# A mixed-expert and attention kernel on one core: cross queries moved without DRAM, side products in other banks, and zero matmuls in the tail

## The diff under test

1. **Cross queries.** qc_scr, `send_cross` and the semaphore qc_out go. `load_cross` moves the parts from q_parts straight into Qs, nine DMAs per unit (three parts i, three blocks j, each 64 KB from 128 partitions to 8), each part as soon as it is there. For unit 3 the last is issued by ACT (`act_move:3.2.2`).
2. **Banks.** `norm_T` for (2,3), (3,1), (3,2) and (3,3) goes to bank 0 and `query:3` to bank 1, instead of 7.
3. **MLP of unit 2** (the third): both halves of `mlp_up:2` stand ahead of `stats:3.3`; before, one half stood ahead of `norm_T:3.3` and one behind it.
4. **Zero matmuls.** Ten warm runs, 23 matmuls, stand behind the last self attention, where one with one matmul stood. Further ahead, 7.9 and 7.5 become 3.7, 5.7 and 1.1.
5. **Order.** The whole ORDER is a new one: `bias:0` stands earlier, `fold:1` ahead of `stats:1.1`, `load_queries:3.0` behind `load_cross:0`, `load_gelu:0` ahead of `keep:cross.3.1`, and most exps and weighs of the middle in other places. UNITS goes from 4 to 5.

```diff
-UNITS = 4
+UNITS = 5
 ORDER = """
...
-keep:cross.3.1 values_T:cross.3.1 add_bias:mlp.2 heads_T:cross.3 load_gelu:0 project:cross.3 stats:3.3 norm_T:3.2
-mlp_up:2.0 apply:3.3 norm_T:3.3 mlp_up:2.1 add_bias:mlp.3 mlp_up:3.0 mlp_up:3.1 mlp_down:2 mlp_down:3
+load_gelu:0 weigh:cross.3.1.0.1 keep:cross.3.1 values_T:cross.3.1 add_bias:mlp.2 norm_T:3.2 warm:7.2 heads_T:cross.3
+warm:7.2 project:cross.3 mlp_up:2.0 mlp_up:2.1 stats:3.3 apply:3.3 warm:7.3 norm_T:3.3 add_bias:mlp.3 warm:7.2
+mlp_up:3.0 mlp_up:3.1 mlp_down:2 mlp_down:3
 """
...
+        def cross_rows(u, j, i):
+            block = NPART * D * j
+            return Qs[u][block + i:block + NPART * D:NPART, :, :]
...
+        NORM_BANK = {(0, 0): SIDE[0], (0, 1): SIDE[1], (2, 3): MAX0, (3, 1): MAX0, (3, 2): MAX0, (3, 3): MAX0}
+        QUERY_BANK = [MISC] * (NU - 1) + [MAX0 + 1]
...
-            def send_cross(u):
-                sp.wait_ge(q_split, Q_SPLITS[("query", u)] + 1)
-                sp.dma_start(qc_scr[u].rearrange("i p n -> p i n"), q_parts[:, :, 0:TU]).then_inc(qc_out, 16)
             def load_cross(u):
+                turn = Q_SPLITS[("query", u)]
                 sp.wait_ge(exp_raw, group_scored(("self", u, NG - 1)))
-                sp.wait_ge(qc_out, 16 * QC_WRITES[u])
-                for j in range(NPART):
-                    sp.dma_start(Qs[u][NPART * D * j:NPART * D * (j + 1), :, :].rearrange("p h n -> p (h n)"),
-                                 qc_scr[u].rearrange("i (d h) n -> d i (h n)", d=D)).then_inc(qc_in[u], 16)
+                for i, (signal, n) in enumerate(((q_hi, turn + 1), (qf_ready, turn), (q_split, turn + 1))):
+                    sp.wait_ge(signal, n)
+                    for j in range(NPART):
+                        if (u, i, j) not in ACT_MOVES:
+                            sp.dma_start(cross_rows(u, j, i), q_parts[:, i, 0:TU]).then_inc(qc_in[u], 16)
...
-                    act.wait_ge(qc_out, 16 * QC_WRITES[previous[1]])
+                    act.wait_ge(qc_in[previous[1]], 16 * NPART * NPART)
...
-                    pe.wait_ge(qc_in[u], 16 * NPART)
+                    pe.wait_ge(qc_in[u], 16 * NPART * NPART)
```

More of the change, by code:

```diff
@@ L90 @@
-cross_max:1.2 cross_max:1.3 max_split:cross.1.0 exp:self.2.1.3.0 weigh:self.2.1.0.1 heads_T:cross.0
-weigh:self.2.1.1.0 max:58 exp:self.2.1.3.1 project:cross.0 max:59 exp:self.3.0.0.0 weigh:self.2.1.1.1
-weigh:self.2.1.2.0 exp:self.3.0.0.1 stats:3.0 apply:3.0 weigh:self.2.1.2.1 exp:self.3.0.1.0 weigh:self.2.1.3.0
-norm_T:3.0 max:60 exp:self.3.0.1.1 max_T:cross.1.0 max:61 weigh:self.2.1.3.1 exp:self.3.0.2.0 max:62 max:63
-mlp_up:0.0 rows:cross.1.0 mlp_up:0.1 keep:self.2.1 max_split:self.3.1 max_T:self.3.1 exp:self.3.0.2.1
@@ L105 @@
-heads_T:self.3 project:self.3 rows:cross.2.0 apply:3.1 stats:2.3 exp:cross.2.1.0.1 warm:7.1 apply:2.3
-add_bias:cross.3 norm_T:3.1 weigh:cross.2.1.0.0 weigh:cross.2.1.0.1 keep:cross.2.1 norm_T:2.3 query:3 send_cross:3
-add_bias:mlp.1 exp:cross.2.0.0.0 values_T:cross.2.1 weigh:cross.2.0.0.0 exp:cross.2.0.0.1 weigh:cross.2.0.0.1
-load_cross:3 keep:cross.2.0 values_T:cross.2.0 mlp_up:1.0 mlp_up:1.1 cross_max:3.0 cross_max:3.1 cross_max:3.2
-cross_max:3.3 max_split:cross.3.0 max_T:cross.3.0 rows:cross.3.0 load_exp:1 mlp_down:1 exp:cross.3.0.0.0
@@ L110 @@
[L110 to L113 removed]
+scores:0 hidden_x:0.0 hidden_x:0.1 scores_norm:0 bias:0 hidden_x:0.2 scores_T:0 scores:1 evidence:0 bias:1
@@ new lines @@
+weigh:cross.2.0.0.1 warm:7.2 norm_T:2.3 keep:cross.2.0 warm:7.2 query:3 add_bias:mlp.1 load_cross:3
+exp:cross.2.1.0.0 exp:cross.2.1.0.1 act_move:3.2.2 weigh:cross.2.1.0.0 values_T:cross.2.0 weigh:cross.2.1.0.1
+keep:cross.2.1 values_T:cross.2.1 mlp_up:1.0 mlp_up:1.1 cross_max:3.0 warm:4.2 cross_max:3.1 warm:4.2 cross_max:3.2
+warm:4.2 cross_max:3.3 max_split:cross.3.0 heads_T:cross.2 warm:4.4 max_T:cross.3.0 rows:cross.3.0 load_exp:1
+mlp_down:1 exp:cross.3.0.0.0 exp:cross.3.0.0.1 project:cross.2 exp:cross.3.1.0.0 weigh:cross.3.0.0.0
```

144 lines of the change are left out of this document (79 added, 65 removed).

## What the kernel has to compute

```python
m = silu(mod) @ ada_w + ada_b          # shift, scale and gate, for attention and MLP
h = layer_norm(x) * (1 + scale_msa) + shift_msa
q, k, v = split(h @ qkv_w + qkv_b)
x = x + (mha(q, k, v) @ self_o_w + self_o_b) * gate_msa        # 16 heads of 8
q = layer_norm(x, norm2_g, norm2_b) @ q_w + q_b
k, v = split(context @ kv_w + kv_b)                            # 77 tokens
x = x + mha(q, k, v) @ cross_o_w + cross_o_b
h = layer_norm(x) * (1 + scale_mlp) + shift_mlp
x = x + (gelu(h @ mlp_w1 + mlp_b1) @ mlp_w2 + mlp_b2) * gate_mlp
```

## Where the time went without the edit

| | us |
|---|---|
| median of three runs | 288.85 |
| the runs | 286.27, 288.85, 292.21 |
| the profiled execution | 289.18 |
| its span, first to last instruction | 287.4 |
| busy: PE, DVE, ACT, POOL | 249.3, 173.0, 149.0, 45.9 |
| mean granted clock of PE | 0.932 |

### One profiled run, no edit

One profiled execution on the slowest core, in us unless ns is written; L12 is line 12 of the kernel. 1 busy time (PEld: TensorE's weight loads), 2 busy tenths in 40 slices (PEclk: granted clock), 3 DMA queues, 4 the chain that ended last, 5 costly groups with the idle time before them and its releaser, 6 DMA issues.

```text
span 287.4 us, 4873 instructions
## 1 busy us (share of the span) xinstructions
PE 249.3 (87%) x1824; PEld 138.8 (48%) x1824; DVE 173.0 (60%) x387; ACT 149.0 (52%) x276; POOL 45.9 (16%) x58
## 2 busy tenths in 40 slices
...
GB/s 188 396 156 184 155 131 2 0 127 111 107 115 5 108 108 165 44 1 81 33 84 2 9 8 105 4 2 3 4 27 102 2 6 27 82 3 22 0 0 39
DMA packets 15941, 19.74 MB, mean 69 GB/s; under 512 B 3429, under 2 KB 13669, under 8 KB 15213
## 3 DMA queue, kind: packets, MB, share of 16 engines
...
HBM read 16.19 MB, written 3.03 MB: 67 GB/s over the span
## 4 chain that ended last, share of the span: by engine, by line
PE 57%; DVE 20%; ACT 10%; issue 5%; DMA 3%; POOL 1%; SPq 1%; DVEq 0%; ACTq 0%; POOLq 0%
PE ps L1161 51%; ACT region L763 7%; DVE neg_max L1039 5%; DVE normed L864 3%; PE ps L1448 2%; DVE stats L848 2%; PE ps L1198 2%; DMA Qs<-q_scr 1%; POOL rstd L556 1%; ACT pv_sb L772 1%; DMA x_sb<-in_x 1%; DVE neg_max L1048 1%; DVE routed L996 1%; PE ps L1390 1%; PE ps L1459 1%
## 5 line engine op out<-in xcount | busy, mean ns | idle before, releaser
L763 ACT ACTIVATE region<-ps 128x512 f32<-128x512 f32 (+1 forms) x160 | 86.7, 594 | 40.2 <-PE ps L1161 38.8
L1039 DVE TENSOR_REDUCE neg_max<-ps 128x2 f32<-128x1024 f32 x64 | 75.9, 1220 | 15.7 <-PE ps L1161 15.0
L1161 PE MATMUL ps<-Qs,k_room 128*128 128x256 bf16 x256 | 42.3, 275 | 2.7 <-ACT region L763 0.8
L1161 PE MATMUL ps<-k_room,Qs 128*128 128x512 bf16 x128 | 37.3, 384 | 6.7 <-DVE neg_max L1039 4.2
L556 POOL TENSOR_TENSOR rstd<-var_eps,minus_half 128x2 f32<-128x2 f32 (+1 forms) x12 | 9.7, 809 | 190.7 <-DVE var_eps L853 190.7
L1161 PE MATMUL ps<-region,V 128*32 128x256 f32 x512 | 38.3, 388 | 0.2 <-ACT pv_sb L772 0.2
L1161 PEld LDWEIGHTS ps<-Qs,k_room 128*128 128x128 bf16 x256 | 19.6, 98 | 25.9 <-ACT region L763 17.5
L1161 PEld LDWEIGHTS ps<-k_room,Qs 128*128 128x128 bf16 x128 | 10.1, 98 | 19.8 <-DVE neg_max L1039 9.3
L1161 PEld LDWEIGHTS ps<-region,V 128*32 128x32 f32 x512 | 11.7, 108 | 15.4 <-issue 10.2
L752 ACT ACTIVATE max_rows<-ps 24x256 bf16<-24x256 bf16 (+2 forms) x13 | 4.8, 368 | 23.9 <-PE ps L1390 23.7
L1048 DVE TENSOR_REDUCE neg_max<-ps 128x8 f32<-128x616 f32 x16 | 12.3, 796 | 8.1 <-PE ps L1161 7.8
...
## 6 DMA issues: line engine op xcount, KB each, us to landing
...
```

The costliest lines, as they stand in the source:

```text
L763: nc.scalar.activation(probs[0:rows_, s % UNITS, j0:j0 + CT // 2, :], ps[0:rows_, EXP0 + e % 2, :].rearrange("p (j n) -> p j n", n=TU), AC ...
L1039: nc.vector.tensor_reduce(neg_max[:, b, t, h:h + MH], ps[:, bank:bank + MH, :], axis=AX, op=ALU.max, negate=True).then_inc(max_read, 1)
L1161: return nc.tensor.matmul(out, lhsT, rhs, start=start, stop=stop)
```

## A guess before measuring

TensorE (PE) was taken to bound the middle; front and tail were costed by steps. Front -1.9, middle 0 and tail -6.95 sum to -8.85, from the 288.85 median to 280.0 us, range 276 to 286.5.

## Timing with the edit

The kernel now needs 3.1% less time.

The changed kernel takes 277.7 us, the median of four executions (276.61 to 278.87), beside 288.66 us for the kernel before on the same chip (median of four): a ratio of 0.969, 95% interval 0.963 to 0.974, so 3.1% faster. 280.0 was forecast, in a range of 276 to 286.5. The profiled execution of after took 276.61 us, the quickest of its four; that of before took 289.18. The two are 12.7 us apart by their spans, 1.7 us more than the medians. Ratios and their intervals go by executions within 1.5% of the quickest of their kernel, medians by all, so the two need not agree.

A forecast was written before the change was run, and what follows sets the result against it.

The forecast's parts named there:

- Front, fold:1: Hand-over from block 0 to 1: fold:1 ahead of rstd cuts the four normed from 3.01 to 1.11 us, -1.9.
- a rival at 0.08: Front, 19.6 to 26.6 us: bias:0 earlier brings full clock, up to 3.4 us more won, 276.6; chance 0.08.
- Middle: 98 to 222 us: new order, UNITS 5 and early warm runs only move waits; taken 0, bounds -7.5 and +4.
- The price of an issue: One issue of a direct cross-query load: taken as 0.70 us, near bounds 0.38 and 0.77.
- the rival of a dear issue: Direct loads on SP, middle and tail: at 1.5 us per issue the kernel takes 290.6 us; chance 0.07.
- First step: Tail, from query:3 to cross_max:3.0: direct loads land at 247.8, so cross_max starts 4.2 us earlier.
- Second step: Tail, from cross_max:3.0 to the exps of cross.3: 7.5 us instead of 8.5, exps 5.2 us earlier.
- Third step: Tail, from the exps of cross.3 to its residual: 12.4 us instead of 11.3, residual 4.1 us earlier.
- The pairs: Tail, two warm pairs of zero matmuls ahead of heads_T:cross.3 and project:cross.3, hidden by nothing: +0.86 us.
- The table load: Tail, load_gelu ahead of keep:cross.3.1: 1.28 + 0.20 us, 0.81 of it idle time anyway, +0.7; no drain.
- Last step: Tail, from the residual of cross.3 to the last: 9.5 us, 2.8 less, with mlp_up:2 beside stats and apply.
- The clock's rival: Tail: clock halves despite warm runs; 284.3 us if the first stretch stays, 282.8 if only the last; chance 0.27.

The follow-up runs named there:

- the two kernels with the one and without the other: Kernel before with direct cross-query loads alone: 289.55 us, ratio 1.011; changed kernel with cross queries through DRAM again: 283.42 us, ratio 0.987.
- the execution with full clock in the tail: Profiled execution of the changed kernel with bias:0 put back behind scores:1; that kernel took 280.06 us, ratio 0.968.

## Afterwards

### Why the prediction was right, and where it was not

The time came out 2.3 us below the forecast, within its own range. Most prices of the steps held, and two larger misses, more won in front and a clock that still fell in the tail, were of opposite sign: that the total came so close is in part luck.

**Front, fold:1: held.** -1.9 forecast; 3.01 to 1.12 by the normed, -2.0 from rstd to the last normed, and 2.2 (0.8 to 3.5) by the time of the kernel in which it alone was changed. Of the cover of 14.21 us that I named, 6.8 us are left behind fold:1 in after.

**Front, the stretch at half clock: a rival at 0.08, which came true in the execution profiled.** rstd of batch 0 came 3.4 us earlier, the very number of that rival. The share of DMA that I held against it did not bind: in after PE works without a pause through 20 to 24 at full clock, with the engines of DMA at a share of 0.37, and through 24 to 28 with them at 0.94.

```profile
20.00:24.00 4.00, 4.00 (x16) 2.14 (x16) 1.77 (x9) 1.89 (x4) 0.00 (x0) 1.00 0.37 57
24.00:28.00 4.00, 4.00 (x29) 3.23 (x28) 2.40 (x6) 2.67 (x6) 2.02 (x2) 1.00 0.94 187
```

It was mis-sized in its chance, not in its price. It also isn't firm: three of nine profiles with the early `bias:0` have such a stretch elsewhere.

**Middle: 0 forecast, -1.5 measured.** SP's order stalled nothing: nine issues in 5.89 us, then the three loads, then the row move at 142.24. My working had 149.7 as its latest time, with part 0 of unit 0 ready at 139.1; in after part 0 is ready at 134.1, which makes that 144.7, so 2.5 us are left. PE's idle time did not change (147.91 - 136.80 = 11.1 of before by the same windows, 146.38 - 135.14 = 11.2 of after). It is the busy time that is 1.7 lower, with the passes nearly the same in number (1237 and 1235). Some 0.6 of this is no gain: four passes of cross scores, which before has ahead of the event that ends the stage, stand behind it in after, in the next stage. No run tells what the other 1.1 are. Timelines of SP, after, the middle of before, and these four passes in before:

```profile
134.18 5.89 SPq L493 DMA_DIRECT2D Qs<-q_parts  x9
140.13 2.07 SPq L481 DMA_DIRECT2D Qs<-q_scr  x3
142.24 0.78 SPq L511 DMA_DIRECT2D Qs<-max_rows  x1
85.89:233.80 147.91, 136.80 (x1237) 66.09 (x1237) 107.11 (x188) 100.73 (x194) 14.14 (x16) 1.00 0.15 44
231.79 0.60 PE L1161 MATMUL ps<-Qs,Kc 128*96 128x256 bf16 x4
```

**The price of an issue: held.** 0.65 measured, 0.70 taken; the rival of a dear issue falls. (The price at which the gain would be gone is 1.39 by that rival's own equation, not 1.41; nothing hangs on it.)

**First step: held in its length, with two small errors that cancel.** 7.1 us from part 0 to cross_max was forecast, 7.09 measured. The eighth issue stands 4.6 behind part 0 (4.9 forecast), the landing took 241.54 - 239.07 = 2.5 us (2.2 forecast). That it would take the clock as well as the loads is shown by the two kernels with the one and without the other: 10.96 and 9.71.

**Second step: under-sized by 0.35, its transfer by 0.7.** 7.5 forecast, 5.14 + 2.71 = 7.85 measured. The scores start 2.71 to 2.84 us behind the row move's issue, not 2.05, in all kernels but the two (before, and before with direct loads alone) that have 3.07 and 3.06. In the earlier trace rows I took the last bytes of the queue for the time at which the waiting engine goes on. From the chain that ended last, after:

```profile
246.68 2.67 DMA Qs<-max_rows
```

**Third step: prices held, the clock did not.** 12.4 forecast; 12.15 at full clock, 13.42 in after, where 250.5 to 254.5 lies at half. The pairs cost 0.86, as forecast. The table load shows no drain: 1.28 at 256.53, and the next operation at 257.83. Since the part of the pairs is as forecast, what was too dear by some 0.25 is the rest of the sum, the load's 0.7 among it. With the load moved back and the pairs in waits the step takes 11.12, 1.03 less; if the pairs' 0.86 is all saved there, some 0.2 is left for the load, which no run shows by itself.

**Last step: 9.5 forecast, 9.77 measured.** Of the gain of 2.6, 2.0 are the clock's, by before with the zero matmuls alone; the words on mlp_up:2 beside stats and apply name the smaller part, 0.4.

**The clock's rival: true in part.** I gave 0.27 to a stretch at half that stays as it was. What came was in between: two short stretches, 7.5 us, in new places, which cost some 1.3 in the third step (13.42 against 12.15) and 0.9 ahead of the query (7.57 against 6.64), both against the execution with full clock in the tail. In the second profile of the changed kernel, and in the one with longer zero runs at the start, the first of the two is 10 us long. The tail from part 0 to the last residual took 38.13 us; 36.5 was forecast, and before took 43.15. The failed sentence is the granted clock of 1.00 in all of the tail: I put the zero matmuls' effect at all or nothing, and by the runs it is about 1% in the old order and less than can be told in the new one, until they stand in the waits ahead of which the clock fell. One of my own signs of being wrong also came, in part: the clock halved again ahead of cross_max:3.0, from 227.0 to 230.5, though it was back at full 11 us before cross_max:3.0 started.

Summed up: front -1.9 became -5.4, the middle 0 became -1.5, the tail up to the last residual -6.95 became -4.7 (+0.4 - 3.9 - 0.3 - 0.4 + 2.1 - 2.6), and 1.1 of chance lies behind it: -12.7 in the two executions profiled, -11.0 by medians.
